# Second half of an expert feed-forward: tokens sorted by expert into 15 tiles in place of all tokens through all experts

**Profile.** The page is one execution under the profiler, slowest core; times in us unless marked ns, Lnnn a source line. Parts: engine busy times, 40 slices in busy tenths (PEclk is TensorE's granted clock), DMA queues, the critical chain, the costliest instruction groups (busy, mean ns, idle before and its releaser), DMA issues. The chain is left out here.

```text
span 1805.2 us, 31230 instructions
## 1 busy us (share of the span) xinstructions
PE 1739.7 (96%) x9153; PEld 862.3 (48%) x9153; DVE 1492.3 (83%) x2398; ACT 1122.2 (62%) x1374; POOL 274.8 (15%) x340
## 2 busy tenths in 40 slices
PE   6977999999999999999999999999999999999998
PEld 4854444444444444444444444444444444444665
DVE  7968988888888888888878797979787888756987
ACT  4555566666666666666666666666666666676665
POOL 4846991000000000000000000000000000000554
PEclk9989999999999999999999999999999999999999
DMA  4001110000000000000000000000000000000000
GB/s 144 2 1 46 60 40 1 0 0 0 0 0 0 0 0 0 0 0 0 0 0 0 0 0 0 0 0 0 0 0 0 0 0 1 0 1 1 1 8 7
DMA packets 15381, 14.08 MB, mean 8 GB/s; under 512 B 5855, under 2 KB 13795, under 8 KB 14950
## 3 DMA queue, kind: packets, MB, share of 16 engines
q1 hardware_dynamic: 15334, 13.49, 2.5%
HBM read 12.96 MB, written 0.52 MB: 7 GB/s over the span
## 5 line engine op out<-in xcount | busy, mean ns | idle before, releaser
L833 ACT ACTIVATE p_arena<-PS 128x1024 f16<-128x1024 f32 (+1 forms) x480 | 484.4, 1009 | 529.5 <-PE PS L1569 529.3
L1569 PE MATMUL PS<-a_arena,z_arena 128*128 (+1 forms) x2832 | 746.4, 380 | 4.3 <-DVE a_arena L1253 4.1
L1569 PE MATMUL PS<-p_arena,z_arena 128*128 128x512 f16 x2800 | 740.4, 379 | 1.4 <-ACT p_arena L843 0.3
L1266 DVE TENSOR_TENSOR p_arena<-p_arena 128x1024 f16<-128x1024 f32 (+1 forms) x480 | 574.2, 1196 | 110.1 <-ACT p_arena L836 99.5
L1234 DVE TENSOR_REDUCE mxs<-PS 128x512 f32 (+1 forms) x900 | 581.8, 667 | 86.6 <-PE PS L1569 83.2
L836 ACT ACTIVATE p_arena<-PS 128x1024 f32<-128x1024 f32 (+1 forms) x480 | 481.9, 1004 | 0.0
L1569 PEld LDWEIGHTS PS<-a_arena,z_arena 128*128 (+1 forms) x2832 | 275.0, 98 | 332.4 <-DVE a_arena L1253 4.4
L1569 PEld LDWEIGHTS PS<-p_arena,z_arena 128*128 (+1 forms) x2800 | 269.2, 98 | 312.1 <-ACT p_arena L843 8.8
L1569 PE MATMUL PS<-z_arena,a_arena 128*128 (+3 forms) x1024 | 353.9, 361 | 10.5 <-DVE mxs L1234 8.2
L617 POOL TENSOR_TENSOR z_arena<-z_arena 128x512 f16<-128x512 f32 x65 | 75.3, 1160 | 1438.8 <-ACT z_arena L906 1438.5
L1569 PEld LDWEIGHTS PS<-z_arena,a_arena 128*128 (+1 forms) x1024 | 97.9, 98 | 143.7 <-DVE mxs L1234 26.4
(11 more groups left out here) (272 smaller groups left out, 924.0 us busy)
## 6 DMA issues: line engine op xcount, KB each, us to landing
w_arena<-in_L_ffn_gate_up_w SPq DMA_DIRECT2D x8, 512.0 KB, 3.7
p_arena<-in_ctx SPq DMA_DIRECT2D x2, 1600.0 KB, 9.1
w_arena<-in_L_ffn_down_w SPq DMA_DIRECT2D x8, 256.0 KB, 4.0
a_arena<-in_L_xattn_Wkv SPq DMA_DIRECT2D x1, 1024.0 KB, 5.8
w_arena<-in_x SPq DMA_DIRECT2D x1, 512.0 KB, 4.1
a_arena<-in_L_xattn_Wo SPq DMA_DIRECT2D x1, 512.0 KB, 6.8
w_arena<-in_L_xattn_Wq SPq DMA_DIRECT2D x1, 512.0 KB
out<-m_arena SPq DMA_DIRECT2D x4, 64.0 KB, 1.6
```

The costliest lines, as they stand in the source:

```text
L833: s.activation(Phi[:, r % 3, 0:w], ps, ACT.Exp, scale=1 / SSC).then_inc(hi_ready, 1)
L1266: v.tensor_tensor(Plo[:, r % 3, at:w], P32[:, r % 2, at:w], Phi[:, r % 3, at:w], ALU.subtract).then_inc(lo_ready, 1)
L1569: return t.matmul(o, l, r, start=start, stop=stop)
```

**Starting point.**

- time, median of 3: 1809.62 us
- profiled execution: its time: 1806.91 us
- profiled execution: its span: 1805.2 us
- PE busy, share of the span: 1739.7 us, 96%
- DVE busy: 1492.3 us, 83%
- ACT busy: 1122.2 us, 62%
- POOL busy: 274.8 us, 15%
- 1740 to 1760 us: PE, DVE, ACT, POOL busy: 19.74, 19.46, 12.40, 11.56 us
- same stretch, granted TensorE clock: 1.00 of full
- 1790 to 1806 us: PE, DVE, ACT, POOL busy; clock: 6.25, 9.37, 4.54, 3.48 us; 0.88
- GpSimd's low part of a unit, 128x512: 1159 ns
- ScalarE, 128x1024 from PSUM to float16: 1009 ns
- last stores of the output, 64 KB each, issue to landing: 1.6 us

**Reference program.**

```python
def swiglu(x, gu_w, dn_w):
    gate, up = split(x @ gu_w, 2)
    return silu(clip(gate, -10, 10)) * up @ dn_w

# ... the mixers and the cross attention give x; then, in float32:
xf = x.reshape(1024, 128)
xn = (xf - mean(xf)) * rsqrt(var(xf) + 1e-5) * ln_gamma + ln_beta
probs = softmax(xn @ router_w)                 # 8 experts
topv, topi = top_k(probs, 2)                   # 2 per token
topv = topv / sum(topv)
comb = sum(one_hot(topi, 8) * topv[..., None], axis=1)
out = zeros_like(xf)
for e in range(8):                             # gate_up 128x1024, down 512x128
    out = out + comb[:, e:e + 1] * swiglu(xn, gate_up_w[e], down_w[e])
out = out + swiglu(xn, shared_gate_up_w, shared_down_w)
```

**Modification.** The first half stays dense. For the second half, while the first still runs, VectorE and TensorE count the pairs of token and expert, give each pair a place in an order sorted by expert (each expert's run rounded up to 128), and build rows of 260 float16: the token's high and low values, its number and its share. GpSimd sends the 1024 rows to DRAM by 8 indirect DMAs of 128 rows, one behind each unit of the first half's last two experts; three loads bring them back as 15 tiles of 128 slots. TensorE reads each tile's expert from SBUF into a register, and all its weight addresses follow from it. A tile is turned (2 matmuls), goes through gate and up (24 matmuls of 128 columns) and down (12), is weighed by the pairs' shares, and is spread to the tokens by 8 matmuls with a 0/1 matrix that VectorE builds; all 15 tiles add up in one PSUM bank. The DRAM rows are zeroed at the program's start. The shared expert of the second half stays dense. Of the diff, the core:

```diff
+SLOTS = 15
+ROW = 2 * D + 4
...
+BEHIND_SHARED = {0: ([("other", E - 1, 0)], [("other", E - 1, 1)]), 1: ([("other", E - 1, 2)], [("other", E - 1, 3)]),
+                 2: ([("shared", 0, 0), ("shared", 0, 1)], [("shared", 0, 2), ("shared", 0, 3)])}
...
+        SLOT_PARTS = [range(0, 3), range(3, 9), range(9, SLOTS)]
...
+            sp.wait_ge(sent, 16 * 2 * HT)
+            for k, r in enumerate(SLOT_PARTS):
+                sp.dma_start(xg_f[:, r.start:r.stop, :],
+                             xg_dram.rearrange("(i p) n -> p i n", p=P)[:, r.start:r.stop, :]).then_inc(xg_ld[k], 16)
...
+            def send_rows(k, t):
+                if (k, t) == (0, 0):
+                    pool.wait_ge(rows_ready, 1)
+                    pool.wait_ge(xg_zero, 16)
+                g.indirect_dma_start(xg_dram, bass.IndirectOffsetOnAxis(ap=posu[:, k, t:t + 1], axis=0), xrow_f[:, k, t, :],
+                                     None).then_inc(sent, 16)
+            hidden_low(0, 0, slo, shi)
+            with pool.Fori(0, 3) as pair:
+                for par in range(2):
+                    expert_low(2 * pair + par, par)
+            for e in (6, 7):
+                expert_low(e, e % 2, [(e - 6, t) for t in range(HT)])
+            hidden_low(UNITS, 1, slo, shi)
+            for i in range(SLOTS):
+                u = unit_of_slots(i)
+                hidden_low(u, u, hh_lo[:, i % 8], hh_hi[:, i % 8])
...
+            def slots_turned(i):
+                act.wait_ge(xt_ps, i + 1)
+                if i >= 3:
+                    act.wait_ge(f_up, unit_of_slots(i - 3) + 1)
+                s.copy(xt[:, i % 3], PS[:, 4, 0:2 * P].rearrange("p (k n) -> p k n", k=2)).then_inc(xt_sb, 1)
+            def weighed_high(i):
+                act.wait_ge(y_ps, i + 1)
+                if i >= 3:
+                    act.wait_ge(comb_ps, i - 2)
+                s.activation(yw[:, i % 3, 0], PS[:, 5 + i % 2, 0:P], ACT.Copy,
+                             scale=xg_f[:, i, D + 1:D + 2]).then_inc(y_hi, 1)
+            silu(0, 0)
             for e in range(E):
-                expert_act(0, e, e % 2)
-            shared_act(1)
-            for e in range(E):
-                expert_act(1, e, e % 2)
-            expert_high(1, E - 1, 1, 3)
+                expert_act(e, e % 2)
+            silu(UNITS, 1)
+            expert_high(E - 1, 1, 3)
+            slots_turned(0)
+            high(UNITS, 1, shi, shared_tile(0, HT - 1) + 1)
+            for i in range(SLOTS + 3):
+                if i + 1 < SLOTS:
+                    slots_turned(i + 1)
+                if i >= 3:
+                    weighed_high(i - 3)
+                if i < SLOTS:
+                    silu(unit_of_slots(i), unit_of_slots(i))
+                if i < SLOTS:
+                    if i >= 8:
+                        act.wait_ge(y_ps, i - 7)
+                    high(unit_of_slots(i), unit_of_slots(i), hh_hi[:, i % 8], tile_of(E - 2 + i // 4, HT - 1) + 1 if i < 8 else 0)
...
+            def hot(piece):
+                if piece == 0:
+                    for k in range(2):
+                        last = v.tensor_tensor(oh[:, k], iota8[:].unsqueeze(1).to_broadcast([P, HT, E]),
+                                               ixf[:, 1, :, k:k + 1].to_broadcast([P, HT, E]), ALU.is_equal)
+                    settle(last)
+                    v.tensor_tensor(cnt, oh[:, 0], oh[:, 1], ALU.add).then_inc(cnt_ready, 1)
+                elif piece == 1:
+                    settle(v.tensor_copy(pf[:, 0], rk[:, 1, 0]))
+                    for t in range(1, HT):
+                        settle(v.tensor_tensor(pf[:, t], pf[:, t - 1], rk[:, 1, t], ALU.add))
+                elif piece == 2:
+                    settle(v.tensor_scalar(ntu, pf[:, HT - 1], float(P - 1), None, ALU.add))
+                    settle(v.tensor_scalar(ntu, ntu, 7, None, ALU.logical_shift_right))
+                    settle(v.tensor_copy(ntf, ntu))
+                    settle(v.tensor_tensor_scan(incl, ones[:, 0:E], ntf, 0.0, ALU.mult, ALU.add))
+                elif piece == 3:
+                    settle(v.tensor_tensor(begin, incl, ntf, ALU.subtract))
+                    settle(v.tensor_scalar(begin, begin, float(P), None, ALU.mult))
+                    settle(v.tensor_tensor(place_in, rk[:, 0], begin.unsqueeze(1).to_broadcast([P, HT, E]), ALU.add))
+                    settle(v.tensor_tensor(place_in[:, 1:HT], place_in[:, 1:HT], pf[:, 0:HT - 1], ALU.add))
+                elif piece == 4:
+                    settle(v.tensor_tensor(pr, oh, place_in.unsqueeze(1).to_broadcast([P, 2, HT, E]), ALU.mult))
+                    settle(v.tensor_reduce(posf.unsqueeze(3), pr, AX.X, ALU.add))
+                    settle(v.tensor_copy(posu, posf))
+                elif piece == 5:
+                    dve.wait_ge(slot_consts, 1)
+                    v.tensor_copy(xrow_f[:, :, :, D], tokid.unsqueeze(1).to_broadcast([P, 2, HT]))
+                    v.tensor_copy(xrow_f[:, :, :, D + 1], wts[:, 1]).then_inc(rows_ready, 1)
+                else:
+                    settle(v.tensor_tensor(reach[0:1], incl[0:1].unsqueeze(1).to_broadcast([1, SLOTS, E]),
+                                           slot_iota[0:1, 0:SLOTS].unsqueeze(2).to_broadcast([1, SLOTS, E]), ALU.is_le))
+                    settle(v.tensor_reduce(etf[0:1].unsqueeze(2), reach[0:1], AX.X, ALU.add))
+                    v.tensor_scalar(etu[0:1], etf[0:1], float(E - 1), None, ALU.min).then_inc(et_ready, 1)
...
+            def choice(i):
+                dve.wait_ge(xg_ld[part_of(i)], 16)
+                if i >= 4:
+                    dve.wait_ge(comb_ps, i - 3)
+                v.tensor_scalar(Cs[:, i % 4], slot_iota, xg_f[:, i, D:D + 1], None, ALU.is_equal).then_inc(c_ready, 1)
+            def weighed_low(i):
+                dve.wait_ge(y_hi, i + 1)
+                v.scalar_tensor_tensor(out=yw[:, i % 3, 1], in0=PS[:, 5 + i % 2, 0:P], scalar=xg_f[:, i, D + 1:D + 2],
+                                       in1=yw[:, i % 3, 0], op0=ALU.mult, op1=ALU.subtract).then_inc(y_lo, 1)
+            clip(0, 0)
+            for e in range(E):
+                expert_dve(e)
+            clip(UNITS, 1)
+            hidden(UNITS - 1, UNITS - 1)
+            for kind, k, t in sum(tiles_at(E - 1, 3), []) + sum(BEFORE_SHARED, []):
+                tile_dve(0, E - 1, kind, k, t)
+            hidden(UNITS, UNITS)
+            for i in range(SLOTS):
+                u = unit_of_slots(i)
+                if i >= 3:
+                    weighed_low(i - 3)
+                clip(u, u)
+                choice(i)
+                for kind, k, t in sum(BEHIND_SHARED.get(i, ()), []):
+                    tile_dve(1, E, kind, k, t)
+                hidden(u, u, up_bank(u))
+                if 4 <= i < 12:
+                    if i == 4:
                         dve.wait_ge(dn_acc, shared_tile(1, 0))
+                    half_norm(0, i - 4, twice=False)
+            for i in range(SLOTS - 3, SLOTS):
+                weighed_low(i)
+            dve.wait_ge(comb_ps, SLOTS)
+            dve.wait_ge(dn_acc, NTILES)
             for t in ALL_TILES:
+                settle(v.tensor_tensor(acc[:, HT + t, :], acc[:, HT + t, :], PS[:, 7, t * P:(t + 1) * P], ALU.add))
                 v.bn_stats(st6[:, t, :], acc[:, HT + t, :]).then_inc(sq_st, 1)
...
+            def turn_slots(i):
+                pe.wait_ge(xg_ld[part_of(i)], 16)
+                if i == 0:
+                    pe.wait_ge(f_hid, UNITS)
+                else:
+                    pe.wait_ge(xt_sb, i)
+                for k in range(2):
+                    last = mm(PS[:, 4, k * P:(k + 1) * P], xg_sb[:, i, k * D:(k + 1) * D], I16[:])
+                last.then_inc(xt_ps, 1)
+            def slots_gate_up(i, o):
+                u = unit_of_slots(i)
+                if o == 0:
+                    pe.wait_ge(xt_sb, i + 1)
+                    pe.wait_ge(f_clip, u - 1)
+                else:
+                    pe.wait_ge(f_hid, u - 2 if i == 0 else u - 1)
+                bank = PS[:, up_bank(u) if o else u % 2]
+                xh, xl = xt[:, i % 3, 0], xt[:, i % 3, 1]
+                for blk in range(4):
+                    hi, lo = (w[:, bass.ds(expert[i] * (2 * F) + (F * o + blk * P), P)] for w in GU_flat)
+                    c = bank[:, blk * P:(blk + 1) * P]
+                    mm(c, hi, xh, stop=False)
+                    mm(c, hi, xl, start=False, stop=False)
+                    last = mm(c, lo, xh, start=False)
+                last.then_inc((f_gate, f_up)[o], 1)
+            def slots_down(i):
+                u = unit_of_slots(i)
+                pe.wait_ge(f_lo, u + 1)
+                if i == 0:
+                    pe.wait_ge(dn_acc, NTILES)
+                elif i >= 2:
+                    pe.wait_ge(y_lo, i - 1)
+                o = PS[:, 5 + i % 2, 0:P]
+                for blk in range(4):
+                    at = slice(blk * P, (blk + 1) * P)
```

(152 more changed lines are left out.)

149 lines of the change are left out of this document (79 added, 70 removed).

**Predicted.** A ring through VectorE and ScalarE, not TensorE, was to bound the second half's tiles; 1809.6 - 3 (tiles) + 8 (before first tile) + 2 (first half) + 2 (end) = 1818.6 us, predicted as 1819, range 1800 to 1842 us.

**After the run.** Slower: a run takes 0.75% more time than it did.

The changed kernel takes 1822.61 us (median of 4 runs, 1822.06 to 1823.34) against 1809.34 us for the kernel before in the same runs: a ratio of 1.0075, 95% interval 1.0058 to 1.0093. It is 13.3 us slower.

A forecast was written before the change was run, and what follows sets the result against it.

The forecast's parts named there:

- the sum: Whole kernel: 1809.6 - 3 (tiles) + 8 (before first tile) + 2 (first half) + 2 (end) = 1818.6 us.
- a ring: Second half's tiles: seven steps through VectorE and ScalarE take about 4.0 us per tile, 60 us for fifteen, saving 3 us.
- TensorE's tile at 2.5 us: Second half: 46 matmuls of 128 columns at 0.055 us each, 38 us for 15 tiles, alone saving 25 us.
- slow issue: Second half's matmuls: register addresses might slow their issue, a risk of a worse time, given no size.
- 8 us uncovered before the first tile: After the last expert's low part: scatter, load, turning and copy follow in series, adding 8 us.
- About 2 us of delay in the first half: First half: ranking, counting and two copies add about 7 us of VectorE work, delaying the kernel about 2 us.
- The end grows by about 2 us: After the tiles: weighing, spreading and four additions lengthen the end by about 2 us.
- The granted clock may fall in the gap: Gap before the first tile: a lower granted clock could make the time worse, given no size.

The follow-up runs named there:

- the run without the pause: Changed kernel with experts fixed at build time and the 8 indirect DMAs left out: 1805.93 us, ratio 0.9983 to the kernel before.

**Why it came out so.**

The kernel became slower by 13.3 us because the sparse half gives back 9.2 us and costs 22.4 us in other places. From the first tile's clip to the last the 14 tiles take 52.0 us where 31 units took 61.2. Against that: 10.5 us between the shared unit and the first tile, 10.9 us net in the first half (7.76 - 1.15 + 4.31), 1.0 us at the end. The largest single loss, the 10.5 us, is a pause of TensorE with two causes of nearly equal length: the last rows' way over DRAM and back, and 15 loads of a register. With both of them away, of the 10.5 us 1.0 was left. Without the sends and with fixed experts (a number built in for each tile, so no register loads and no register addresses) the kernel took 1805.9 us, ratio 0.9983 (0.9974 to 0.9993).

- **The forecast.** 1819 us, in 1800 to 1842, slower with a chance of 0.77. Direction and range held. That the sum came within 4 us of the time is in part luck: its tiles were 6 us and its end 1 us too dear, its pause 2.5 us and its first half 9 us too cheap.
- **TensorE doesn't stay the bound, a ring does: a tile's product, high part, turned copy, weighing, low weighing, clip and silu wait for one another through VectorE and ScalarE, at 4.0 us per tile.** The ring is there and closes in 3.62 us, 0.4 less than forecast, so the tiles gave back 9 us in place of 3. But the step was incomplete: I priced TensorE's tile at 2.5 us from matmuls with fixed addresses. In the steady tiles those with addresses from a register take 0.081 and 0.094 us in place of 0.056, and TensorE needs 3.64 us itself. With the ring alone opened (weighing moved behind the silu and the product) a steady tile still took 3.64 us; with fixed experts alone 3.62 us; with both 2.81 us, and the kernel 1810.7 us, ratio 1.0005 (0.9995 to 1.0014). The forecast named slow issue as a risk on top of the ring. In the steady tiles it was a second limit at the same height, which cost nothing on top and hid the other; from the third tile to the fifth it did add: 8.8 us, and 7.6 with fixed experts.
- **8 us uncovered before the first tile, from scatter and load in series.** Measured 10.5 us. The chain over DRAM is real, but 15 loads of a register on TensorE's queue, 0.67 us apart, run beside it and end about 1 us after it; the forecast hadn't them. Without the sends the stretch took 13.0 us, with fixed experts 12.0, with both 3.6 (13.1 in the changed kernel, 2.6 before the change).
- **About 2 us of delay in the first half.** This is the term that was mis-sized most: 10.9 us. Without the 15 small VectorE instructions that turn counts into places the kernel took 1819.0 us, and 3.8 us of the 7.8 in the ranking stretch were gone. I had counted busy time and divided it by idle time; but the work sits in ten units, where most of the small instructions start only after the one before, 0.20 us apart, and two of them, and a third small one there, each took 0.7 to 0.9 us more beside a GpSimd instruction. The other 4.0 us lie where the counting, the two copies and the tiles' experts stand, twice what I had for all of it together. The sends' 4.3 us I hadn't priced at all: without the sends the last expert took 3.5 us again in place of 7.8. GpSimd had time to spare over the stretch as a whole (11.56 us busy in 20), but its low part stands on the path to each unit's down product, and 0.98 us for a send beside 1.17 us for a low part makes 2.34 us per unit where TensorE needs 1.96.
- **The end grows by about 2 us.** It grew by 1.0 us.
- **The granted clock may fall in the gap.** It fell: 0.74 over the 9 us of the pause and 0.50 over the 5 us behind it. The first tiles pay: from the first tile's clip to the second's it took 4.3 us, and 2.9 us in the run without the pause, where the clock stayed at 1.00.

What stays open: of the other 4.0 us of the ranking stretch, 2.4 lie where the two copies of the rows stand, 1.1 where the tiles' experts are worked out and 0.9 where the counting stands (0.4 come back), but no run took one of these out.

**What to carry to other kernels.**

When dense work is replaced by sparse work, the sum of the matmuls says little of the time: follow one tile around all engines, and price what the data's own order needs (rank, send, fetch back, load into registers) where it stands, not by its busy time. If undoing one suspect changes little, it isn't cleared: here two pairs of causes hid each other. From the first tile to the last, fixed experts alone saved 2.0 us, the opened ring 0.4 us, the two together 10.8 us. From the shared unit to the first tile, leaving out the sends saved 0.1 us, fixed experts 1.1 us, the two together 9.5 us. What I would try next, and no run here tried: load the registers early, between matmuls that have slack, and keep sends off an engine that each unit waits for.

**What the runs showed of the hardware.**

- In steady tiles a matmul of 128 columns started every 0.081 us when its weight address came from a register and every 0.094 us when its moving address did; with fixed addresses every 0.056 us. In the second tile, among matmuls with fixed addresses, 12 with register addresses started every 0.057 us. At 512 columns the kernel before shows no such cost: in its attention three matmuls with a weight address from a register take 0.65 us, 0.216 each, as those with fixed addresses do.
- A load of one value from SBUF into TensorE's register took 0.30 us, and with the register instructions behind it the next followed after 0.67 us. Fifteen of them fill 10 us of TensorE's queue, and with nothing to wait for but them TensorE still stood for 8.4 us.
- An instruction of VectorE on 8 elements per partition took 1.1 us beside a GpSimd instruction and ended with it; others of that size took 0.17 us.
- A pause of 2.5 us of TensorE was followed by a granted clock of 0.66 over the 5 us behind it, and six matmuls of 512 columns took 2.6 us there, twice their time at full clock.
